# Moving two groups of tensors by 64 and 128 bytes in a two-layer graph network on one core

## The chip, the core and the metric

One core of a Trainium2 chip runs the whole kernel. The metric is the device time of one launch in microseconds (us); lower is better. TensorE (PE) runs at a granted clock of 1.2 or 2.4 GHz, and the profile gives it for each stretch.

## The reference

There are 625 nodes with 256 features each and 20625 edges, which are sorted by destination. Each edge has 256 features for layer 0 and 64 for layer 1.

```
def _L0_gnn_ref(node_feat, edge_feat, src, dst, ...):
    e = relu(edge_feat @ We1 + be1) @ We2 + be2
    msg = relu(node_feat[src] + e)
    out_h = segment_sum(msg, dst)
    return relu(((1 + eps) * node_feat + out_h) @ Wn1 + bn1) @ Wn2 + bn2
def _L1_gnn_ref(x, edge_index, edge_attr, ...):
    ei = concatenate([x[src], edge_attr], axis=-1)
    core = relu(ei @ W1 + b1) @ W2 + b2
    msg = sigmoid(ei @ Wg + bg) * core
    out = segment_sum(msg, dst) + x
    return layernorm(out) * gamma + beta
x = layernorm(x + layer0(x)); return layernorm(x + layer1(x))
```

We1 is 256 x 512 and We2 512 x 256: they are the two matrices of layer 0's message. W1 and Wg are 320 x 256, W2 is 256 x 256.

## The kernel before

The edges are worked off in 41 blocks of 512 (the last has 256), in four tiles of 128 edges. The order on each engine is written out by hand, with two steps in the body of a loop, and the engines meet at semaphores. There is no planner. The work of three blocks is in flight at any time: while PE multiplies block b by the first matrix, it multiplies block b - 1 by the second one, and scatters block b - 2.

Precision is kept by splitting. A float32 tensor is written as two tensors of the type float32r (a high part and the rest), and three products are summed: high by high, rest by high, high by rest. Both parts of a tensor have the same shape, and each part's size is a multiple of 256 bytes, so both parts begin at the same place modulo 256.

**Layer 0.** A block's features are loaded by SP into `raw`. ACT copies them into `xh` (L401) and POOL puts the rest into `xl` (L346). On PE, `h_mm` (L569) makes 24 matmuls of 512 columns a block: the stationary operand is a 128 x 128 piece of `we1`, the moving operand 512 columns of `xh` or `xl`. ACT evacuates into `hh` and `hf` (L430, L433), DVE makes the rest `hl` (L873). `z_mm` (L585) makes 48 matmuls of 256 columns a block: the stationary operand is a piece of `hh` or `hl`, the moving one a row of `we2`. POOL gathers the source nodes by indirect DMAs into `xg` (L337), DVE adds them (L882), and the message is split into three bf16 parts in `mf`, `rf` and `low`. The `scatter` (L553) multiplies these parts, as stationary operands, by 32 columns of `onehot`: 24 matmuls a block.

**Between the layers** lie the node matrices in plain float32: L641, L651 and L670. One such product has two MATMUL records. Matmuls of a tile of ones by itself (L604) fill waits on PE; `ones_f` is both the stationary and the moving operand there.

**Layer 1.** SP loads the split edge attributes into `xh`, both parts one above the other in the partitions. `u_mm` (L722, L723) makes 8 matmuls of 256 columns a block, with a piece of `xh` as the stationary operand and `wp_hi` or `wp` as the moving one. `th_mm` transposes the gathered rows of `xg` (L703, `ident` is the moving operand) and adds two matmuls of 512 columns to each half (L705, L707): here `wp_hi` and `wp` are stationary and `xh` moves. `c_tile` (L735) makes 24 matmuls of 256 columns, with `hh` and `hl` stationary and `w2` moving. The scatter follows as in layer 0.

**Where the tensors lie.** Each tensor takes one range of bytes, the same in every partition, and the tensors follow one another in the order of their `sb(...)` lines. In the kernel before, these begin at the following places modulo 256, and every piece that a matmul of these lines takes begins a multiple of 256 bytes further on:

| tensors | start modulo 256 |
|---|---|
| `raw`, `xh`, `xl`, `xg`, `mf_gate`, `rf`, `low`, `onehot` | 0 |
| `hh`, `hl` (behind the 64 bytes of `apart`) | 64 |
| `we1`, `we2`, `w2`, `wp_hi`, `wp`, `wn2`, `ident`, `ones_f` | 128 |

Of the kernel before, what the change touches and what calls it, by code (L numbers as in the profile page):

```python
# [32 lines left out]
P = 128  # L33
# [62 lines left out]
def gnn_two_layers(nc, x, xT, src, dst, dst_first, efT, eaT, We1, be1, We2, be2, Wn1, bn1, Wn2, bn2, eps,  # L96
                   W1, b1, W2, b2, Wg, bg, gamma, beta, out):
    with ExitStack() as ctx:
        def sb(name, shape, dt=F32):
            return ctx.enter_context(nc.sbuf_tensor(name, shape, dt))  # L100
# [14 lines left out]
        we2_raw = sb("we2_raw", [P, KH, D])  # L115
        w2_raw = sb("w2_raw", [P, KD, D])
        wp_raw = sb("wp_raw", [P, 2 * D])
        we1 = [sb(f"we1_{n}", [P, KD, HID], F32R) for n in "hl"]
        we2 = [sb(f"we2_{n}", [P, KH, D], F32R) for n in "hl"]
        w2 = [sb(f"w2_{n}", [P, KD, D], F32R) for n in "hl"]  # L120
        wp_hi = sb("wp_hi", [P, 2 * D], F32R)
# [21 lines left out]
        iota = sb("iota", [P, NWIN * WIN])  # L143


        raw = sb("raw", [P, 2, KD, BLK])
        xh = sb("xh", [P, 2, KD, BLK], F32R)
        xl = sb("xl", [P, 2, KD, BLK], F32R)
# [11 lines left out]
        r1T = xg[:, :, :, :].rearrange("p a t d -> p (a t d)")[:, 0:KH * NODES].rearrange("p (k n) -> p k n", k=KH)  # L160
        pt = mf_gate[0:NP, :, :, :, :].rearrange("p g a t d -> p (g a t d)")[:, 0:NT * 2 * D].rearrange("p (t d) -> p t d", t=NT)
        onehot = sb("onehot", [P, 2, TPB, WIN], BF16)
        sb("apart", [P, 16])
        hh = sb("hh", [P, 2, KH, BLK], F32R)
        hl = sb("hl", [P, 2, KH, BLK], F32R)
        hf = sb("hf", [P, 2, BLK])
# [972 lines left out]
```

## Time and profile before

| | |
|---|---|
| median of 3 runs | 847.84 us (847.27 to 848.01) |
| the profiled execution's own time | 847.31 us |
| its span, first to last instruction | 845.4 us |
| PE busy | 804.2 us, 95% of the span |
| mean granted clock of the span | 0.984 |

The rows below come from this one execution. A matmul's busy time contains its latency, and matmuls overlap, so the number to read is the step from one matmul's start to the next one's. The timeline prints starts to 0.01 us; a step of some nanoseconds is read over many matmuls. The profile writes f32 for float32r and for plain float32 alike.

### The profile page before, as it was taken

What the parts mean: (1) busy time and instruction counts of PE and PEld (TensorE: products, weight loads), DVE (VectorE), ACT (ScalarE), POOL (GpSimd) and SP (SyncE); (2) the same over time, 40 slices, a digit from 0 to 9 for tenths busy, and PEclk for the clock granted to TensorE, in tenths of its full rate; (3) what the DMA queues carried; (4) which work ended last, traced back from release to release, by engine and by line L of the source; (5) the groups of instructions that cost most, each with busy time, mean ns of one, the idle gap of its engine ahead of it and who ended that gap; (6) DMA issues with size and microseconds to landing.
All of it is one profiled execution on the core that took longest, in us unless ns stands there. A gap on an engine that the chain in (4) does not pass through costs nothing.

```text
span 845.4 us, 19982 instructions
## 1 busy us (share of the span) xinstructions
PE 804.2 (95%) x6958; PEld 733.4 (87%) x6958; DVE 638.3 (76%) x958; ACT 465.7 (55%) x731; POOL 489.9 (58%) x417
## 2 busy tenths in 40 slices
PE   7899999999999999999999998979999999999981
PEld 5789889988998899889988997779999999999981
DVE  5498777677667776776677664449999999999984
ACT  4376665666566656665666543225555555555531
POOL 3577666566656665666566630166676676666600
PEclk9999999999999999999999999989999999999996
DMA  4874433443344334433443220167776766666710
GB/s 155 263 223 138 137 106 101 134 136 102 104 136 136 106 102 133 136 102 104 136 136 106 73 66 24 61 197 203 215 207 199 215 205 199 205 198 206 214 30 31
DMA packets 63703, 120.11 MB, mean 142 GB/s; under 512 B 9980, under 2 KB 31590, under 8 KB 63671
## 3 DMA queue, kind: packets, MB, share of 16 engines
q0 software_dynamic: 20864, 63.89, 27.3%
q1 hardware_dynamic: 42374, 55.82, 21.4%
q8 instruction: 17, 0.28, 0.1%
q14 instruction: 16, 0.12, 0.0%
q10 hardware_dynamic: 432, 0.00, 0.0%
HBM read 106.50 MB, written 13.18 MB: 142 GB/s over the span
## 4 chain that ended last, share of the span: by engine, by line
PE 85%; DMA 5%; DVE 3%; issue 3%; POOL 1%; SPq 0%; ACT 0%; DVEq 0%; ACTq 0%; POOLq 0%
PE bank L585 26%; PE bank L569 13%; PE u_banks L569 12%; PE bank L735 12%; PE bank L553 6%; PE bank L703 4%; PE u_banks L722 3%; PE bank L705 2%; PE bank L707 2%; PE u_banks L723 2%; DMA xg<-ptab,src_all 1%; DMA be2b<-in_be 1%; POOL xg L337 1%; PE bank L604 1%; DMA xtab<-yn 1%
## 5 line engine op out<-in xcount | busy, mean ns | idle before, releaser
L337 POOL DMA_INDIRECT xg<-ptab,src_all x162 | 171.4, 1058 | 92.8 <-DVE mf_gate L997 42.1
L337 POOL DMA_INDIRECT xg<-xtab,src_all x162 | 170.7, 1054 | 56.5 <-issue 40.3
L585 PE MATMUL bank<-we_h,hh 128*128 128x256 f32 x648 | 181.3, 280 | 0.0
L585 PE MATMUL bank<-we_l,hh 128*128 128x256 f32 x648 | 181.1, 280 | 0.0
L585 PE MATMUL bank<-we_h,hl 128*128 128x256 f32 x648 | 180.8, 279 | 0.0
L346 POOL TENSOR_TENSOR xl<-raw,xh 128x1024 fp32r<-128x1024 f32 (+1 forms) x40 | 94.4, 2361 | 121.0 <-ACT xh L401 121.0
L873 DVE TENSOR_TENSOR hl<-hf,hh 128x512 fp32r<-128x512 f32 (+1 forms) x164 | 116.6, 714 | 60.3 <-ACT hf L433 60.0
L585 PEld LDWEIGHTS bank<-we_h,hh 128*128 128x128 f32 x648 | 121.7, 188 | 2.0 <-issue 0.4
L439 ACT ACTIVATE mf_gate<-mf_gate 128x512 f32<-128x512 f32 x81 | 51.2, 633 | 130.2 <-DVE mf_gate L882 128.4
L585 PEld LDWEIGHTS bank<-we_l,hh 128*128 128x128 f32 x648 | 121.4, 187 | 1.6
L585 PEld LDWEIGHTS bank<-we_h,hl 128*128 128x128 f32 x648 | 121.5, 188 | 0.0
L896 DVE TENSOR_TENSOR low<-rf 128x512 bf16<-128x512 f32 x81 | 106.6, 1316 | 0.1
L882 DVE TENSOR_TENSOR mf_gate<-bank,xg 128x512 f32<-128x512 f32 x81 | 55.9, 691 | 52.5 <-PE bank L585 50.8
L501 ACT ACTIVATE hh<-bank 128x512 fp32r<-128x512 f32 (+1 forms) x82 | 48.6, 593 | 80.2 <-PE bank L707 80.2
L890 DVE TENSOR_TENSOR rf<-mf_gate 128x512 f32<-128x512 f32 x81 | 71.1, 877 | 28.6 <-ACT mf_gate L439 28.6
L735 PE MATMUL bank<-w_h,hh 128*128 128x256 f32 x324 | 90.7, 280 | 0.4 <-ACT bank L510 0.4
L735 PE MATMUL bank<-w_l,hh 128*128 128x256 f32 x324 | 90.8, 280 | 0.0
L735 PE MATMUL bank<-w_h,hl 128*128 128x256 f32 x324 | 90.4, 279 | 0.0
L569 PE MATMUL bank<-xh,we_h 128*128 128x512 f32 (+1 forms) x164 | 68.9, 420 | 9.2 <-issue 3.7
L430 ACT ACTIVATE hh<-bank,be1c 128x512 fp32r<-128x512 f32 (+1 forms) x82 | 56.0, 683 | 37.1 <-PE bank L569 33.2
L510 ACT ACTIVATE bank<-b2b 128x512 f32<-128x512 f32 x81 | 48.7, 602 | 41.5 <-DVE mf_gate L1029 36.8
L569 PE MATMUL bank<-xl,we_h 128*128 128x512 f32 (+1 forms) x164 | 64.9, 396 | 0.0
(133 smaller groups left out, 2071.7 us busy)
## 6 DMA issues: line engine op xcount, KB each, us to landing
raw<-in_efT SPq DMA_DIRECT2D x40, 512.0 KB, 4.1
eparts<-ex SPq DMA_DIRECT2D x80, 128.0 KB
xh<-eparts SPq DMA_DIRECT2D x40, 256.0 KB
er<-in_eaT SPq DMA_DIRECT2D x80, 64.0 KB
xg<-xtab,src_all POOLq DMA_INDIRECT x162
xg<-ptab,src_all POOLq DMA_INDIRECT x162
ptab<-mf_gate SPq DMA_DIRECT2D x5, 250.0 KB
wn<-in_Wn SPq DMA_DIRECT2D x2, 512.0 KB
```

What stands on the lines that cost most here:

```text
L337: nc.gpsimd.indirect_dma_start(xg[:, q, t, 0:width], None, table, bass.IndirectOffsetOnAxis(ap=src_all[:, b * TPB + t:b * TPB + t + 1].bit ...
L346: nc.gpsimd.tensor_tensor(xl[:, q, :, 0:e], raw[:, q, :, 0:e], xh[:, q, :, 0:e].bitcast(F32), ALU.subtract).then_inc(L[0]["lo_done"], 1)
L430: nc.scalar.activation(hh[:, q, m, 0:e], bank[m][:, 0:e], ACT.Relu, bias=be1c[:, m:m + 1])
L439: nc.scalar.activation(mf[:, q, tiles, :], mf[:, q, tiles, :], ACT.Relu).then_inc(L[0]["relu_done"], 1)
L553: mm = nc.tensor.matmul(bank[6 + u][:, f * WIN:(f + 1) * WIN], part, onehot[:, u, t, :], start=(t == 0 and n == 0), stop=(t == tiles_of(b) ...
L569: mm = nc.tensor.matmul(bank[m][:, 0:e], we1[w][:, k, m * P:(m + 1) * P], v[:, q, k, 0:e], start=(n == 0), stop=(n == len(passes) - 1))
L585: mm = nc.tensor.matmul(bank[4 + c][:, (t % 2) * D:(t % 2 + 1) * D], v[:, q, k, t * P:(t + 1) * P], we2[w][:, k, :], start=(n == 0), stop= ...
L735: mm = nc.tensor.matmul(bank[4 + c][:, (t % 2) * D:(t % 2 + 1) * D], lhs, rhs, start=False, stop=(n == len(passes) - 1), skip_group_check= ...
L873: nc.vector.tensor_tensor(hl[:, q, m, 0:e], hf[:, m % 2, 0:e], hh[:, q, m, 0:e].bitcast(F32), ALU.subtract).then_inc(L[0]["hl_done"], 1)
L882: nc.vector.tensor_tensor(mf[:, q, 2 * c:2 * c + 2, :], bank[4 + c][:, :].rearrange("p (t d) -> p t d", t=2), xg[:, q, 2 * c:2 * c + 2, 0: ...
L890: nc.vector.tensor_tensor(rf[:, q, tiles, :], m, upper(m), ALU.subtract).then_inc(L[0]["rest_done"], 1)
L896: nc.vector.tensor_tensor(low[:, q, tiles, :], rf[:, q, tiles, :], upper(rf[:, q, tiles, :]), ALU.subtract).then_inc(L[0]["mp2_done"], 1)
```

## The change

Three tensors that nothing uses are declared, and one that was there grows. No instruction is added, removed or reordered.

```
+        sb("before_we1", [P, 16])
         we1 = [sb(f"we1_{n}", [P, KD, HID], F32R) for n in "hl"]
+        sb("behind_we1", [P, 48])
         we2 = [sb(f"we2_{n}", [P, KH, D], F32R) for n in "hl"]
...
+        sb("ahead", [P, 32])
         raw = sb("raw", [P, 2, KD, BLK])
         xh = sb("xh", [P, 2, KD, BLK], F32R)
         xl = sb("xl", [P, 2, KD, BLK], F32R)
...
-        sb("apart", [P, 16])
+        sb("apart", [P, 48])
         hh = sb("hh", [P, 2, KH, BLK], F32R)
```

One element is 4 bytes. `we1` moves by 64 bytes; all that stands from `we2` to `iota` moves by 64 + 192 = 256; all from `raw` to `onehot` moves by 256 + 128 = 384; `hh` and what follows moves by 384 + 128 = 512. Modulo 256, therefore, `we1` goes from 128 to 192, the group of `raw` to `onehot` goes from 0 to 128, and everything else stays.

## Rows read from the trace of the kernel before

**Rows 1.** The page: busy time, and slices of the span with the granted clock.

```profile
PE 804.2 (95%) x6958; PEld 733.4 (87%) x6958; DVE 638.3 (76%) x958; ACT 465.7 (55%) x731; POOL 489.9 (58%) x417
...
PEclk9999999999999999999999999989999999999996
```

**Rows 2.** The page: the chain that ended last, by engine.

```profile
PE 85%; DMA 5%; DVE 3%; issue 3%; POOL 1%; SPq 0%; ACT 0%; DVEq 0%; ACTq 0%; POOLq 0%
```

**Rows 3.** Busy time of each engine in a stretch of either layer.

```profile
97.00:480.00 383.00, 381.30 (x3031) 344.31 (x3030) 273.43 (x382) 240.25 (x380) 246.51 (x192) 1.00 0.42 119
590.00:820.00 230.00, 227.78 (x2462) 216.73 (x2461) 224.16 (x327) 123.92 (x180) 143.23 (x135) 1.00 0.66 194
```

**Rows 4.** Timeline of PE over one block of layer 0, and into the next.

```profile
301.87 0.40 PE L569 MATMUL bank<-xl,we_h 128*128 128x512 f32 x1
...
307.24 0.28 PE L585 MATMUL bank<-we_h,hh 128*128 128x256 f32 x1
...
312.77 0.28 PE L585 MATMUL bank<-we_h,hl 128*128 128x256 f32 x1
...
313.77 0.50 PE L569 MATMUL bank<-xh,we_h 128*128 128x512 f32 x1
314.10 0.39 PE L569 MATMUL bank<-xl,we_h 128*128 128x512 f32 x1
314.33 0.40 PE L569 MATMUL bank<-xh,we_l 128*128 128x512 f32 x1
...
314.81 0.40 PE L569 MATMUL bank<-xl,we_h 128*128 128x512 f32 x1
...
316.19 0.40 PE L569 MATMUL bank<-xl,we_h 128*128 128x512 f32 x1
```

**Rows 5.** Timeline of PE near the start: L569 at the lower clock, then the higher.

```profile
19.94 0.63 PE L569 MATMUL bank<-xh,we_h 128*128 128x512 f32 x1
...
22.50 0.63 PE L569 MATMUL bank<-xh,we_h 128*128 128x512 f32 x1
```

**Rows 6.** Timeline of PE between the layers: plain float32 matmuls, and ones by ones.

```profile
523.78 5.34 PE L651 MATMUL bank<-wn,xg 128*125 128x256 f32 x24
528.97 0.38 PE L661 MATMUL bank<-ident,x 125*128 125x125 f32 x2
...
543.03 9.09 PE L604 MATMUL bank<-ones_f 128*128 128x128 f32 x80
551.88 0.37 PE L722 MATMUL u_banks<-wp_hi,xh 128*128 128x256 f32 x1
```

**Rows 7.** Timeline of PE over parts of a block of layer 1.

```profile
640.55 0.48 PE L705 MATMUL bank<-xh,wp_hi 128*128 128x512 f32 x1
640.87 0.39 PE L707 MATMUL bank<-xh,wp 128*128 128x512 f32 x1
641.10 0.28 PE L735 MATMUL bank<-w_h,hh 128*128 128x256 f32 x1
...
643.81 0.28 PE L735 MATMUL bank<-w_h,hl 128*128 128x256 f32 x1
...
644.75 0.28 PE L723 MATMUL u_banks<-wp,xh 128*128 128x256 f32 x1
...
645.58 0.60 PE L703 MATMUL bank<-ident,xg 128*128 128x128 f32 x4
```

**Rows 8.** Timeline of POOL: the last gather for the block of L703 at 645.58.

```profile
640.84 0.96 POOL L337 DMA_INDIRECT xg<-ptab,src_all  x1 [0.30 <-issue]
```

**Rows 9.** Waits of POOL in the stretch of layer 0, by line.

```profile
L346 POOL TENSOR_TENSOR xl<-raw,xh 128x1024 fp32r<-128x1024 f32 x32 | 76.4, 2386 | 104.1 <-ACT xh L401 104.1
```

More of the change, by code:

```diff
@@ L117, in gnn_two_layers @@
         wp_raw = sb("wp_raw", [P, 2 * D])
+        sb("before_we1", [P, 16])
         we1 = [sb(f"we1_{n}", [P, KD, HID], F32R) for n in "hl"]
+        sb("behind_we1", [P, 48])
         we2 = [sb(f"we2_{n}", [P, KH, D], F32R) for n in "hl"]
@@ L143, in gnn_two_layers @@
         iota = sb("iota", [P, NWIN * WIN])
+        sb("ahead", [P, 32])
         raw = sb("raw", [P, 2, KD, BLK])
@@ L162, in gnn_two_layers @@
         onehot = sb("onehot", [P, 2, TPB, WIN], BF16)
-        sb("apart", [P, 16])
+        sb("apart", [P, 48])
         hh = sb("hh", [P, 2, KH, BLK], F32R)
```

## The prediction, made before the changed kernel was run

> **What bounds the kernel now.** I first read the busy times and the clock slices on the page: PE is busy for 95% of the span, and the granted clock is at its higher level, 2.4 GHz, in nearly every slice [rows 1]. The chain of work that ended last comes next: 85% of it is PE [rows 2]. Then the table of two stretches, one in either layer: PE is busy for 381.30 of 383.00 us in layer 0 and for 227.78 of 230.00 us in layer 1, while no other engine fills its stretch; DVE comes nearest, with 224.16 us in layer 1 [rows 3]. So the kernel ends when PE has got through its matmuls, and the question is how long a step from one matmul to the next takes.
>
> For that I read starts in the timeline. In layer 0, L569 goes from 301.87 to 307.24 us in 23 steps, which is 233.5 ns for 512 columns; L585 goes from 307.24 to 312.77 in 47 steps, 117.7 ns for 256 columns [rows 4]. In layer 1, L735 goes from 641.10 to 643.81 in 23 steps, 117.8 ns, and the lines of `u_mm` from 644.75 to 645.58 in 7 steps, 118.6 ns [rows 7]. At one column per cycle of 2.4 GHz, 512 columns are 213.3 ns and 256 are 106.7. Each of these steps is thus 9 to 11% over the columns.
>
> Three rows say what this excess is not. At the lower clock, 1.2 GHz, L569 takes 2.56 us for six steps [rows 5], 426.7 ns, which is the columns and nothing more. The plain float32 matmuls of L651 take 5.19 us for 24 steps, 216.3 ns [rows 6]; per record they take two cycles for each of 256 columns, 213.3 ns, and hardly anything more. So the excess belongs to reading one float32r column per cycle at the high clock. That could be a price of the stream by itself, or a meeting of the two reads that run side by side (the moving operand, and the next stationary piece), which would depend on where they begin. The second is supported by L569's own rows: between 314.33 and 314.81 two steps take 0.48 us, 240 ns each, and between 314.81 and 316.19 six take 1.38, 230 ns each [rows 4]. The same instruction on the same shapes has an upper and a lower level.
>
> **The change, part by part.** No instruction, wait or DMA is added, removed or moved past a queue. Only starts modulo 256 change. For each pair I write the start of the stationary operand less that of the moving one, modulo 256.
>
> `h_mm` (L569): before 128 - 0 = 128, after 192 - 128 = 64. It has 24 matmuls in each of 40 full blocks. The first in a block waits for its load (0.33 us from 313.77 to 314.10 [rows 4]), which I leave as it is; 23 x 40 = 920 steps remain. The cost of a new distance is not in this trace, so I bound it. At best the excess goes and the step is that of L651's 512 cycles, 216.3 ns: 920 x 17.2 ns = 15.8 us less. At worst a load no longer runs beside the stream: L705, whose following load comes late, takes 0.32 us where L707 takes 0.23 [rows 7], so 90 ns more a step and 82.8 us more in all. Between these I take the nearest value, the same line's own lower level for all steps: 233.5 - 230 = 3.5 ns, times 920 is 3.2 us less. The reason for a value on the faster side is that L585 and L735, the lines with the smallest excess per matmul, have the distance 64 - 128 = 192, which is 64 away from an equal start, as the new 64 is; 128 is the old distance of L569 and also of `u_mm`, which is 0.9 ns a step slower than L585 on the same 256 columns [rows 4, 7].
>
> `z_mm` (L585) and `c_tile` (L735): both operands keep their starts modulo 256. Zero; nothing has to hide it.
>
> `u_mm` (L722, L723) and `th_mm` (L705, L707): the distance goes from 128 to 0. There are 2 x 162 steps of the first and 2 x 82 of the second, 488 in all. The nearest pair with the distance 0 is a tile of ones by itself, L604: 9.09 us for 80, less some 0.28 us of the last one's latency, over 79 steps is 111.5 ns [rows 6]. It has 128 columns at two cycles, 106.7 ns, so an equal start costs 4.8 ns there, no more than other pairs pay, but not at one column per cycle. At best these steps lose the excess of `u_mm`, 118.6 - 106.7 = 11.9 ns, 5.8 us; at worst they pay the 90 ns of the late load, 43.9 us. I take zero, by L604's row.
>
> The transposes (L703) go from a distance of 128 to 0 too, and the node product L651 likewise. Both are in plain float32, of which L651's row shows no excess; zero for both. The scatter keeps a distance of 0, since both its operands move by the same 128.
>
> ACT, DVE and POOL read and write operands that begin 64 or 128 bytes later, and the DMAs into `raw`, `xh` and `xg` land 128 bytes later. Zero on the path: in layer 0, POOL waits for ACT for 104.1 us at L346 alone [rows 9], and in layer 1 the last gather of a block has been issued at 641.80 while PE begins to use it at 645.58 [rows 8, 7], 3.8 us for the landing. If that cover were gone, a landing later by 1 us in each of 41 blocks would cost 41 us; nothing in the rows points to it.
>
> The sum: 847.3 - 3.2 = **844.1 us** for an execution like the profiled one, which is 0.5 us under the median of the three runs, 847.84 us. The step that a faster PE meets next is DVE in layer 1, which has 2.6% left [rows 3]; the gain lies in layer 0, where DVE has 29%.
>
> **The rivals.**
>
> *Nothing changes.* The excess is a price of the stream by itself. For it: L585 and `u_mm` differ by 0.9 ns only, though their distances are 192 and 128, and the excess of L569 over 512 columns (20.2 ns) is about twice that of L585 over 256 (11.0 ns), although there is one load per matmul in both. Against it: L569's two levels. Time: 847.3 us. A page speaks for this rival: the Trainium skill, SBUF — State Buffer, section "Who interferes with whom", gives PE two independent read ports, one for the moving operand and one for the weights, and has PE wait on nobody; by that rule the sum is 847.3 us. The trace neither refutes nor shows it, since the two levels of L569 may have another cause.
>
> *The excess goes by half or more.* L569 falls halfway to L651's rate, 8.6 ns a step: 920 x 8.6 = 7.9 us, 839.4 us; all of it gives 831.5 us. For it: the half-rate rows prove that PE can read without the excess. Against it: L585, at a distance that mirrors the new one, still pays 11.0 ns.
>
> *Slower: equal starts collide in layer 1.* Place: `u_mm` and `th_mm`, whose two reads would begin at the same place modulo 256, while L569 gains nothing. Price: L569's swing between its levels, 10 ns, on 488 steps is 4.9 us: 852.2 us. For it: before, no pair that reads one float32r column per cycle has equal starts, so nothing vouches for it. Against it: L604. It decides from 1.7 us on, 3.5 ns a step; with the gain of 3.2 us in L569 it would need 10 ns a step.
>
> **How the numbers follow.** I give the forecast (L569 at its lower level, the rest unchanged) 0.43, nothing 0.30, the large gain 0.10, and the collision 0.17. The likeliest time is 844.1 us; its own range, from 2 to 6 ns a step, is 841.8 to 845.5. A measurement can tell 0.2%, 1.7 us, from no change. Faster by more than that are the forecast and the large gain, 0.53; within 0.2% is nothing, 0.30; slower is the collision, 0.17. For the range I reach to 836 us, which takes in the half gain and leaves out a chance of about 0.05 for the full one, and to 852.2 us, the collision at its nearest price, leaving out about 0.1 for a dearer one. That is wide because a distance not in this trace has no row of its own.
>
> **What would show each step.** In the timeline after, L569's 23 steps in a block of layer 0 take 5.29 us or less instead of 5.37. L585's and L735's steps stay at 117.7 and 117.8 ns; if they move, distance modulo 256 is not what counts. The `u_mm` steps stay near 118.6 ns; at 122 or more the collision is there. If every step is as before and the time within 1.7 us, the price is the stream's own. The prediction is wrong in its cause if the time changes while L569's steps do not, for instance because L703 begins to wait for the gathers.

## The result and the profile after

The changed kernel takes 0.9977 times as long as the one before (95% interval 0.9967 to 0.9988): medians of 846.18 and 848.81 us over 20 runs each. That is 0.23% less, where 0.55% less was forecast against that median of before; the sign was right, the size less than half. The profiled execution took 847.39 us, with a span of 845.6.

The page and the stretches first (columns as in [rows 1] and [rows 3]); the change adds three lines, so L569 is now L572, L585 is L588 and L735 is L738.

```profile
PE 805.8 (95%) x6958; PEld 733.4 (87%) x6958; DVE 636.9 (75%) x958; ACT 466.3 (55%) x731; POOL 491.6 (58%) x417
...
97.00:480.00 383.00, 381.20 (x3027) 343.80 (x3026) 273.39 (x382) 240.53 (x380) 245.81 (x192) 1.00 0.40 118
590.00:820.00 230.00, 227.51 (x2462) 215.81 (x2460) 224.97 (x328) 124.83 (x182) 146.16 (x136) 1.00 0.66 195
```

PE fills both stretches as before, so the steps have to be read. The timeline of PE over a block of layer 0 (`h_mm`, then `z_mm`) and over two blocks of `c_tile` in layer 1:

```profile
301.73 0.39 PE L572 MATMUL bank<-xl,we_h 128*128 128x512 f32 x1
...
307.10 0.28 PE L588 MATMUL bank<-we_h,hh 128*128 128x256 f32 x1
...
312.63 0.28 PE L588 MATMUL bank<-we_h,hl 128*128 128x256 f32 x1
...
636.72 0.28 PE L738 MATMUL bank<-w_h,hh 128*128 128x256 f32 x1
...
639.42 0.28 PE L738 MATMUL bank<-w_h,hl 128*128 128x256 f32 x1
...
643.15 0.28 PE L738 MATMUL bank<-w_h,hh 128*128 128x256 f32 x1
...
645.75 0.28 PE L738 MATMUL bank<-w_h,hl 128*128 128x256 f32 x1
```

`h_mm`: 5.37 us for 23 steps, 233.5 ns, exactly as in [rows 4]. `z_mm`: 5.53 for 47, 117.7 ns, as before. But `c_tile` has two kinds of blocks: 2.70 us for 23 steps in the first, 117.4 ns, and 2.60 in the second, 113.0 ns. Before, it took 2.71 [rows 7].

From here on a step is the mean over the starts inside a block, without the first, from the trace's starts in nanoseconds, and a line's step is the mean over its full blocks (those that a lower clock touched left out). By that, `c_tile` runs in 23 of 40 blocks at 113.3 ns a step and in 17 at 117.8, with no values between; before, all 40 ran at 117.8. The line's mean fell from 117.8 to 115.2: 2.6 ns x 23 x 40 is 2.4 us less. `h_mm` went from 232.8 to 233.3 ns, 0.5 us more. Together the steps give 1.9 us less, which is also what 0.23% comes to. That agreement is luck, because not all of it is time: the profiled executions took 847.31 us before and 847.39 after. Three stretches, each cut at the starts of the same matmuls in both kernels, show more: 31 blocks of layer 0, from the last full block of `h_mm` to the first of `c_tile`, and 35 blocks of layer 1. The first three lines are the kernel before, the others the changed one.

```profile
84.10:458.70 374.60, 372.76 (x2983) 336.62 (x2978) 267.21 (x374) 235.18 (x372) 240.99 (x187) 1.00 0.42 119
494.50:564.20 69.70, 62.70 (x431) 52.76 (x428) 30.54 (x68) 20.62 (x42) 15.60 (x15) 0.95 0.26 74
590.00:812.30 222.30, 221.34 (x2374) 210.62 (x2373) 216.46 (x313) 120.72 (x175) 143.23 (x135) 1.00 0.68 200
...
83.60:458.80 375.20, 373.26 (x2983) 336.67 (x2979) 267.76 (x374) 235.45 (x372) 240.74 (x187) 1.00 0.40 119
494.70:567.40 72.70, 64.32 (x429) 53.79 (x426) 30.96 (x68) 20.64 (x42) 17.35 (x16) 0.93 0.27 79
592.00:813.10 221.10, 219.92 (x2373) 208.75 (x2372) 216.07 (x314) 120.79 (x175) 144.47 (x135) 1.00 0.68 201
```

Layer 0 takes 0.6 us more, of which the steps of `h_mm` give 0.4. In the 35 blocks of layer 1 the steps of `c_tile` give 2.3 us, but the stretch is only 1.2 us shorter. Half goes to a wait: behind `u_mm`, PE waits for the gathered rows that it transposes. The same place in a block, before and after:

```profile
594.37 0.28 PE L723 MATMUL u_banks<-wp,xh 128*128 128x256 f32 x1
594.49 0.60 PE L703 MATMUL bank<-ident,xg 128*128 128x128 f32 x4
...
596.26 0.28 PE L726 MATMUL u_banks<-wp,xh 128*128 128x256 f32 x1
596.76 0.65 PE L706 MATMUL bank<-ident,xg 128*128 128x128 f32 x4 [0.22 <-DMA xg<-ptab,src_all]
```

This step is 0.12 us in most blocks. What goes beyond it adds up to 0.9 us in the 35 blocks before, in one block, and to 2.1 us in the changed kernel, in seven.

Between the layers the changed kernel's execution lost 3.0 us, at a mean granted clock of 0.93 in place of 0.95; the rest of the span (its start, the last blocks of layer 0, the first of layer 1 and the end) is 2.2 us shorter. The clock also bears on the 20 runs. Their mean granted clock is 0.9840; that of the 73 runs of the kernel before that were listed with their clocks beside the later experiments is 0.9818. At like clocks the changed kernel is faster on average by 1.4 us (0.982 and 0.983; 22 runs before, 4 after) and 0.8 us (0.984 and 0.985; 15 and 7 runs). So some 0.5 to 1.1 us of the 1.9 go with a higher clock, and whether the change brings that clock is not shown.

What gain the steps show thus came from the one layer-1 line whose operands keep their distance from each other, and none of it from the line that the forecast rested on.

### The profile page after: what moved, and what is told of

It reads as the page before. It is cut to its first block, busy times and chain, and to the rows that moved or that the text cites. A ratio compares the mean times of both kernels' runs of the same rounds, so it can differ in the third digit from the quotient of the medians.

```text
span 845.6 us, 19982 instructions
## 1 busy us (share of the span) xinstructions
PE 805.8 (95%) x6958; PEld 733.4 (87%) x6958; DVE 636.9 (75%) x958; ACT 466.3 (55%) x731; POOL 491.6 (58%) x417
## 4 chain that ended last, share of the span: by engine, by line
PE 86%; DVE 4%; DMA 3%; issue 3%; POOL 2%; SPq 0%; ACT 0%; DVEq 0%; ACTq 0%
PE bank L588 27%; PE bank L572 14%; PE u_banks L572 13%; PE bank L738 11%; PE bank L556 5%; PE bank L706 4%; PE u_banks L725 2%; PE bank L708 2%; PE bank L710 2%; PE u_banks L726 2%; POOL xg L340 2%; DMA xg<-ptab,src_all 2%; DMA be2b<-in_be 1%; PE bank L607 1%; PE u_banks L673 1%
## 5 line engine op out<-in xcount | busy, mean ns | idle before, releaser
L588 PE MATMUL bank<-we_h,hh 128*128 128x256 f32 x648 | 181.3, 280 | 0.0
L588 PE MATMUL bank<-we_l,hh 128*128 128x256 f32 x648 | 181.1, 279 | 0.0
L588 PE MATMUL bank<-we_h,hl 128*128 128x256 f32 x648 | 180.8, 279 | 0.0
L588 PEld LDWEIGHTS bank<-we_h,hh 128*128 128x128 f32 x648 | 121.7, 188 | 1.8
L588 PEld LDWEIGHTS bank<-we_l,hh 128*128 128x128 f32 x648 | 121.4, 187 | 1.7
L588 PEld LDWEIGHTS bank<-we_h,hl 128*128 128x128 f32 x648 | 121.6, 188 | 0.0
L899 DVE TENSOR_TENSOR low<-rf 128x512 bf16<-128x512 f32 x81 | 104.8, 1294 | 0.1
L738 PE MATMUL bank<-w_h,hh 128*128 128x256 f32 x324 | 90.1, 278 | 0.4 <-ACT bank L513 0.4
L738 PE MATMUL bank<-w_h,hl 128*128 128x256 f32 x324 | 89.9, 277 | 0.0
L738 PE MATMUL bank<-w_l,hh 128*128 128x256 f32 x324 | 89.9, 277 | 0.0
L572 PE MATMUL bank<-xh,we_h 128*128 128x512 f32 (+1 forms) x164 | 69.2, 422 | 7.9 <-issue 5.8
L572 PE MATMUL bank<-xh,we_l 128*128 128x512 f32 (+1 forms) x164 | 65.3, 398 | 0.0
```

The costliest lines, as they stand in the source:

```text
L572: mm = nc.tensor.matmul(bank[m][:, 0:e], we1[w][:, k, m * P:(m + 1) * P], v[:, q, k, 0:e], start=(n == 0), stop=(n == len(passes) - 1))
L588: mm = nc.tensor.matmul(bank[4 + c][:, (t % 2) * D:(t % 2 + 1) * D], v[:, q, k, t * P:(t + 1) * P], we2[w][:, k, :], start=(n == 0), stop= ...
L738: mm = nc.tensor.matmul(bank[4 + c][:, (t % 2) * D:(t % 2 + 1) * D], lhs, rhs, start=False, stop=(n == len(passes) - 1), skip_group_check= ...
L899: nc.vector.tensor_tensor(low[:, q, tiles, :], rf[:, q, tiles, :], upper(rf[:, q, tiles, :]), ALU.subtract).then_inc(L[0]["mp2_done"], 1)
```

## The experiments

The theory after the result: a chain of float32r matmuls has a step that depends on the **distance** of its two operands modulo 256, and a chain of 256 columns has two step levels, 113.3 and 117.8 ns, of which a whole block takes one, by how the chain ahead of it hands over (that last part stayed unproven). Rivals: the distance modulo 512 (`w2` moved by 256, `hh` by 512); the absolute place of `we1`; and chance in each execution.

All edits are to the kernel before, unless another is named; pads are float32 words in each partition.

**We1 alone, and the xh group alone.** Two halves of the change.

```
# e1: we1 64 bytes later
+        sb("before_we1", [P, 16])   # ahead of we1
+        sb("behind_we1", [P, 48])   # behind it
# e2: raw to onehot 128 bytes later
+        sb("ahead", [P, 32])        # ahead of raw
-        sb("apart", [P, 16])
+        sb("apart", [P, 48])
```

> Only the two parts of we1 begin 64 bytes later; everything behind them moves by 256 and keeps its start modulo 256, xh too. Theory A (the distance of xh from wp in layer 1, through the way in which th_mm hands over to c_tile, decides whether a block of c_tile runs at 117.8 or 113.3 ns a step): all 40 full blocks of c_tile at 117.8 ns, time as before within 1 us. Theory B (the start of c_tile's own operands modulo 512 decides): here their distance modulo 512 is as in the changed kernel (w2 moved by 256, hh by 256: as before in truth, so B too gives 117.8). Theory C (the levels fall by chance in each execution): some blocks at 113.3. For h_mm, distance 192 in place of 128: the step of 233.5 ns moves by less than 1 ns if the distance modulo 256 does not count there, as in the changed kernel.

> Only the group from raw to onehot begins 128 bytes later modulo 256; we1, we2, w2 and wp stay where they were. Theory A: about 24 of 40 blocks of c_tile at 113.3 ns, the others at 117.8, mean 115.3, as in the changed kernel, and 2.5 us less than before. Theory C: some blocks at 113.3 by chance, not the same share. If we1 were what brings the gain: all at 117.8 and no gain. h_mm with distance 0: 233 ns a step if the distance does not count there; 240 or more if equal starts collide.

Measured: each half alone is four times as good as both together. With `we1` alone the ratio is 0.9902 (0.9881 to 0.9922), 840.18 us; with the group alone 0.9899 (0.9881 to 0.9917), 840.41 us. The steps say most of why. With `we1` alone, in the timeline of PE over a block of layer 0:

```profile
296.53 0.40 PE L571 MATMUL bank<-xl,we_h 128*128 128x512 f32 x1
...
301.81 0.28 PE L587 MATMUL bank<-we_h,hh 128*128 128x256 f32 x1
...
307.14 0.28 PE L587 MATMUL bank<-we_h,hl 128*128 128x256 f32 x1
```

`h_mm` takes 5.28 us for its 23 steps, and over all blocks 229.2 ns a step: 3.6 ns less, 3.3 us in 920 steps. `z_mm` takes 5.33 us in place of 5.53; 36 of its 40 blocks run at 113.3 ns, though its operands did not move against each other. Its mean, 113.8, is 4.0 ns less over 1880 steps, 7.5 us. That sum of 10.8 us is somewhat over the 8.3 that the ratio gives; a second execution below has fewer of these blocks. Here the steps are time: 31 blocks of layer 0, cut as above, take 366.0 us in place of 374.6. `c_tile` stays at 117.8 in all. Theory A held for `c_tile`; my clause on `h_mm`, a move of less than 1 ns, missed.

With the group alone, `h_mm` has the distance 0 and 227.5 ns, 4.9 us less; `c_tile` has 23 of 40 blocks at 113.3, as in the changed kernel, 2.4 us less; `z_mm` has one. The sum, 7.3 us, is 0.86%, within the interval, but what `c_tile` gains is not time in this execution: the 35 blocks of layer 1 take 222.3 us as before, since the wait for the gathered rows grows from 0.9 to 3.3 us. The 4.9 us of `h_mm` stay; what makes up the rest of the 1% is open. This profiled execution, 845.95 us, was the slowest of its seven, and the mean granted clock of the seven is 0.9844. Equal starts do not collide in `h_mm`; at 512 columns they are the best seen.

**All of it by 256, and the changed kernel again.**

```
# e3: all starts modulo 256 as before; w2 256 and hh 512 bytes later, as in the changed kernel
+        sb("behind_we1", [P, 64])
-        sb("apart", [P, 16])
+        sb("apart", [P, 80])
```

> Every start modulo 256 is as before; we2, w2, wp and the group of raw move by 256 and hh, hl by 512, as in the changed kernel, so that the distances modulo 512 are those of the changed kernel. Theory A: all blocks of c_tile at 117.8 ns and the time as before. Theory B: c_tile at 113.3 ns in about 24 of 40 blocks and 2.5 us less than before.

> The changed kernel once more. Theory A: again about 24 of 40 blocks of c_tile at 113.3 ns, mean step 115 to 115.6 ns, and all of z_mm's full blocks at 117.8. Theory C: another share, perhaps none.

Moving by 256: ratio 1.0000 (0.9990 to 1.0011), `h_mm` 232.9, and `z_mm` and `c_tile` at 117.8 in all blocks. The rival of 512 is out. The changed kernel again: 19 of 40 blocks of `c_tile` at 113.3, none of `z_mm`; its 35 blocks of layer 1 take 221.8 us, 0.4 us less than before, with 2.0 us of the wait for the gathered rows. Chance alone is out as the cause, but the share moves by some blocks between executions.

**Distance or absolute place.**

```
# e5: we1 192 later, the group 128 later:  before_we1 48, behind_we1 16, ahead 32, apart 48
# e6: the group 192 later:                 ahead 48, apart 32
# e7: we1 and the group both 64 later:     before_we1 16, behind_we1 48, ahead 16, apart 64
# e8: hh and hl 64 later:                  apart 32
```

> we1 begins 192 bytes later and the group of raw 128 bytes later, so that h_mm has the distance 192 (as with we1 alone moved) and layer 1 has the distance 0 (as in the changed kernel). If h_mm's distance sets its own step and z_mm's level, and xh against wp sets c_tile's: h_mm at 229.2 ns, z_mm at 113.3 in about 36 of 40 blocks, c_tile at 115.4; the two gains add: 840.2 - 2.4 = 837.8 us. If the two interfere as in the changed kernel: 840 us or more.

> Only the group of raw moves, by 192: h_mm has the distance 128 - 192 = 192 modulo 256, th_mm 192 and u_mm 64. If distance is what counts: h_mm at 229.2 ns and z_mm at 113.8 as with we1 alone moved, though we1 stands where it was. th_mm with 192 may hand over to c_tile as h_mm does to z_mm: c_tile then at 113.3 ns in most blocks, 836 us; if not, at 117.8 and 840 us. If the absolute place of we1 counts: h_mm at 232.8 and 848 us.

> we1 and the group of raw both begin 64 bytes later: h_mm keeps its distance of 128, with we1 at the same place as in the run with we1 alone. If distance counts: h_mm at 232.8 ns and z_mm at 117.8, as before; c_tile, behind th_mm with a distance of 64, at 117.8 or with some blocks at 113.3; 845 to 848 us. If the place of we1 by itself counts: h_mm at 229.2, z_mm at 113.8, 840 us.

> Only hh and hl (and what follows) begin 64 bytes later, so that z_mm and c_tile have the distance 0 in place of 192; h_mm and th_mm are as before. If the two levels belong to the way a chain of 256-column matmuls is entered: the same two levels, perhaps in other blocks, 842 to 848 us. If a chain's own distance sets its levels: other steps than 113.3 and 117.8 ns for z_mm and c_tile, and a time up to 10 us either way. h_mm's 232.8 ns stays in both.

`h_mm` settles it: 229.2 and 229.3 ns in e5 and e6, the value of the distance 192, wherever the two tensors stand; 232.3 in e7, where both moved together and `we1` stands as in e1. The distance counts, the place does not. Time follows: e7 is at 1.0008 (0.9996 to 1.0020), with `c_tile` at 117.8 in all.

The levels of `z_mm` did not follow as I expected: 9 blocks of 40 at 113.3 in e5 and none in e6, with the same distance in `h_mm`. So e5 gives 0.9924 (0.9903 to 0.9946), 841.74 us, and e6 0.9962 (0.9947 to 0.9976), 845.49 us, where I had expected 837.8 us and at most 840 us if `h_mm`'s distance set `z_mm`'s level. `h_mm`'s distance alone does not bring `z_mm` to the lower level. In e6, `u_mm` has the distance 64 and falls from 118.3 to 115.5 ns, 0.8 us in 280 steps (116.1 in e7, where its distance is 192).

In e8 `z_mm` and `c_tile` have the distance 0. Their timeline, over a block of `z_mm`:

```profile
309.59 0.28 PE L585 MATMUL bank<-we_h,hh 128*128 128x256 f32 x1
...
315.22 0.28 PE L585 MATMUL bank<-we_h,hl 128*128 128x256 f32 x1
```

5.63 us for 47 steps: 119.9 ns in all 40 blocks, 119.6 for `c_tile`. The ratio is 1.0083 (1.0065 to 1.0100), the dearest move of this study. The distance that is best at 512 columns is the worst at 256; so a chain's own distance sets which levels it has.

**The hand-over.** While the last matmul of `h_mm` streams `xl`, the first piece of `hh` is loaded; that pair, `hh` against `xh` or `xl`, has a distance too: 64 before and in e1, 192 in the changed kernel, e2 and e5, 128 in e6.

```
# e9: we1 64 later as in e1, and wp_hi, wp 128 later:  + sb("before_wp", [P, 32]), + sb("behind_wp", [P, 32])
# e12: we1 128 later:  before_we1 32, behind_we1 32
# e11: e1 again
# e10: the order on PE in layer 0
                     if inside(b):
                         h_mm(b, q)
+                    if inside(b - 2):
+                        scatter(0, b - 2, q, gen)
                     if inside(b - 1):
                         z_mm(b - 1, 1 - q)
...
-                    if inside(b - 2):
-                        scatter(0, b - 2, q, gen)
```

> we1 begins 64 bytes later as in the best run so far, and wp_hi and wp 128 bytes later, so that layer 1 has the distance 0 of the changed kernel while xh stays at 0. If the pair in hand matters alone: h_mm 229.2, z_mm 113.8 as with we1 alone, c_tile 115.4 as in the changed kernel, 837.5 to 838 us. If c_tile's level comes from the pair at the hand-over (hh, the next stationary operand, against xh, the last moving one: 64 here and before, 192 in the changed kernel): c_tile stays at 117.8 or goes to 113.3 in nearly all blocks, but not the same half of them.

> Only we1 moves, by 128: h_mm has the distance 0, as in the run with xh alone, but xh stays at 0, and the hand-over pair hh against xh stays at 64. h_mm at 227.5 ns. If h_mm's own distance sets z_mm's level: z_mm at 117.7 as with xh alone, 843 us. If the hand-over pair sets it: z_mm at 113.8 as with we1 moved by 64, 835 us. c_tile at 117.8 in both.

> The kernel with we1 alone moved by 64, once more. If addresses fix the levels: z_mm at 113.3 in 30 to 40 of its 40 full blocks, h_mm at 229.2, c_tile at 117.8 in all. If each execution falls into its levels by chance: another share of z_mm, as low as none.

> The kernel before, with each block's scatter in layer 0 ahead of z_mm instead of behind it; no address changes. If the way a chain is entered decides its level: z_mm, now entered from the scatter's short bf16 matmuls, runs at another level than 117.8 ns in many blocks (113.3), 840 to 846 us. If its own distance decides: 117.8 in all blocks and 847 to 850 us.

e12, `h_mm` and `z_mm` over a block:

```profile
299.22 0.39 PE L571 MATMUL bank<-xl,we_h 128*128 128x512 f32 x1
...
304.46 0.28 PE L587 MATMUL bank<-we_h,hh 128*128 128x256 f32 x1
...
310.00 0.28 PE L587 MATMUL bank<-we_h,hl 128*128 128x256 f32 x1
```

5.24 us for 23 steps of `h_mm`, over all blocks 227.9 ns: the distance 0 again, with `xh` where it was before. But `z_mm` takes 5.54 us and stays at 117.8 in all 40 blocks, although its hand-over pair is that of e1. The ratio 0.9945 (0.9926 to 0.9963) is what `h_mm` alone gives, 4.5 us or 0.53%. So the hand-over pair by itself does not set the level either. e9 shows the same for `c_tile`: with the distance 0 in `th_mm` but a pair of 64, it has 8 blocks at 113.3, not the 23 of a pair of 192. There `z_mm` has 33; the ratio is 0.9910 (0.9894 to 0.9927), no better than e1. e1 again has 28 blocks of `z_mm` at 113.3, in 840.91 us.

e10 did not move the level: entered from the scatter, `z_mm` stays at 117.8 ns, so another entry need not mean another level. It takes 1.0100 (1.0079 to 1.0121), for a reason of its own, in PE's waits:

```profile
PE bank L553 <- DVE low L896: 11.4, 4, 5.2
```

The scatter of the first blocks waits for DVE 11.4 us in all (1.0 before), and PE's mean clock falls to 0.972.

**What c_tile's level hangs on, and the last distance.**

```
# e13: the changed kernel, and wp_hi, wp 128 later (th_mm back at 128):  before_wp 32, behind_wp 32
# e14: hh and hl 128 later:  apart 48
# e15: e14 and we1 64 later:  before_we1 16, behind_we1 48, apart 48
# e16: e14 again;  e17: e13 again
```

> The changed kernel with wp_hi and wp 128 bytes later, so that th_mm and u_mm go back to the distance 128 of before, while hh against xh at the hand-over keeps the 192 of the changed kernel. If c_tile's share of blocks at 113.3 ns needs the distance 0 in th_mm: 117.8 in all 40 blocks, and the changed kernel's 2.5 us of gain are gone. If the hand-over pair of 192 is enough: 113.3 in about 20 blocks.

> The kernel before with hh and hl 128 bytes later: z_mm and c_tile get the distance 64, which their 256-column chains have not had yet; h_mm and th_mm as before. If 64 is to 256 columns what 192 is (levels 113.3 and 117.8): 839 to 848 us by the share of the lower level. If it is like the distance 0: 119.8 ns in all blocks and 854 us.

> The same distance 64 for z_mm and c_tile, with we1 64 bytes later, so h_mm at 229.2 ns (distance 192) and a hand-over pair of 192. If z_mm's lower level needs its own distance to be 192: no block at 113.3 and 845 us or more. If h_mm's distance 192 brings it whatever z_mm's own distance is: 28 or more blocks at 113.3 and 840 us.

> The run with hh at the distance 64 from we2 and w2 once more. Its profiled execution was the slowest of ten, with 4 of 40 blocks of z_mm at 113.3 ns, and the steps account for 0.1% of the 0.4% measured. If shares differ between executions: an execution near the median of 845 us with some 20 blocks of z_mm or c_tile at the lower level. If the steps do not explain the time: again few blocks there, in an execution of about 845 us.

> The changed kernel with wp moved back to its old distance, once more. If th_mm's distance 0 is what lets c_tile into the lower level: again 0 to 2 of 40 blocks at 113.3 ns. If the first look was a chance: about 20.

With `th_mm` back at its old distance, a block of `c_tile` in e13:

```profile
636.41 0.28 PE L740 MATMUL bank<-w_h,hh 128*128 128x256 f32 x1
...
639.13 0.28 PE L740 MATMUL bank<-w_h,hl 128*128 128x256 f32 x1
```

2.72 us, and 113.3 ns in 1 block of 40, then in none of 40 in the second execution. So `c_tile`'s lower level, at its own distance of 192, hangs on the distance 0 of `wp_hi` and `wp` from `xh`; `u_mm` went back with `th_mm`, so which of the two it is was not separated. By time this is not resolved: 0.9983 (0.9964 to 1.0001) holds both no gain and the changed kernel's.

With the distance 64 in `z_mm` (e14, e15), its blocks have the two levels again, but hardly use the lower: 4 and 3 of 40 in the two executions of e14, none in e15 despite `h_mm` at 229.2 there. e15's ratio of 0.9968 (0.9953 to 0.9984) is `h_mm`'s 3.3 us. e14 is at 0.9960 (0.9948 to 0.9971), and its steps account for 0.1%. A second execution does not help: it took 849.18 us, with 3 blocks at the lower level, not an execution near the median of 844.96. That gap stays open.

The runs side by side; each distance is that of the stationary operand less the moving one, modulo 256, and the counts are blocks of 40 at 113.3 ns in one profile (two where it was run twice):

| run | h_mm | th_mm | z_mm, c_tile | hh less xh | h_mm, ns | z_mm low | c_tile low | ratio |
|---|---|---|---|---|---|---|---|---|
| before | 128 | 128 | 192 | 64 | 232.8 | 0 | 0 | 1 |
| changed | 64 | 0 | 192 | 192 | 233.3 | 1, 0 | 23, 19 | 0.9977 |
| e1 | 192 | 128 | 192 | 64 | 229.2 | 36, 28 | 0, 0 | 0.9902 |
| e2 | 0 | 0 | 192 | 192 | 227.5 | 1 | 23 | 0.9899 |
| e3 | 128 | 128 | 192 | 64 | 232.9 | 0 | 0 | 1.0000 |
| e5 | 192 | 0 | 192 | 192 | 229.2 | 9 | 23 | 0.9924 |
| e6 | 192 | 192 | 192 | 128 | 229.3 | 0 | 0 | 0.9962 |
| e7 | 128 | 64 | 192 | 0 | 232.3 | 0 | 0 | 1.0008 |
| e8 | 128 | 128 | 0 | 128 | 232.5 | all 119.9 | all 119.6 | 1.0083 |
| e9 | 192 | 0 | 192 | 64 | 229.2 | 33 | 8 | 0.9910 |
| e12 | 0 | 128 | 192 | 64 | 227.9 | 0 | 0 | 0.9945 |
| e13 | 64 | 128 | 192 | 192 | 233.3 | 0, 1 | 1, 0 | 0.9983 |
| e14 | 128 | 128 | 64 | 192 | 232.9 | 4, 3 | 0, 0 | 0.9960 |
| e15 | 192 | 128 | 64 | 192 | 229.2 | 0 | 1 | 0.9968 |

`z_mm` goes low in most blocks where three distances come together (192 in `h_mm`, 192 its own, 64 at the hand-over), and `c_tile` in about half where three others do (0 in `th_mm`, 192 its own, 192 at the hand-over). For `z_mm`, e12 takes away the first and e5 and e6 the third; its own distance was taken away only beside a hand-over pair of 192 (e15 against e5, 0 blocks in place of 9). For `c_tile`, e13 takes away the first and e9 the third; its own distance was never changed with the other two kept. A rule that would have named these ahead was not found.

e1 and e2 are faster than both kernels: about 1% below the one before and 0.75% below the changed one, each with half of the change.

## Why the prediction was right or wrong

- **PE's steps bound the kernel, and starts modulo 256 move them.** Right in layer 0, where DVE, ACT and POOL had room: 31 blocks take 8.6 us less in e1. In layer 1 only in part. The gathers, put at zero on the path, took back half or more of `c_tile`'s gain in two executions of the changed kernel, and all of it in e2. The prediction names this wait as one of its signs of being wrong.
- **The excess depends on where the two reads begin.** Right for a part of it, and shown: `h_mm` takes 227.5 to 233.3 ns with the distance alone. The rival that the stream pays all of it by itself is out, but at the best distance 14 ns over the 213.3 of the columns are left, in every run. By the Trainium skill, SBUF — State Buffer, section "Who interferes with whom", PE's two read ports are independent and PE waits on nobody; by that rule none of these moves would change a step. The measured steps differ from that, and the measurement decides. That the reads meet inside the memory is an inference; the trace shows only the steps.
- **`h_mm` falls to 230 ns at the distance 64.** This is the step that failed. I took 64 as 192 seen from the other side, since both are 64 from an equal start. The runs show 233.3 ns at 64 and 229.2 at 192: the sign of the distance matters. The forecast value was near that of 192, and in place of the term of 3.2 us less stands 0.5 us more.
- **The two levels of `h_mm` in [rows 4]** were the right sign to follow, but I read them as a choice between a good and a bad step within reach of this change. In that block the steps run from 228 to 241 ns in a pattern that comes back every seven steps; the 240 and the 230 ns are parts of this pattern, all at one distance.
- **`z_mm` and `c_tile` cost nothing, since their distance stays.** Wrong for `c_tile`, whose steps give 2.4 us. The prediction adds that if these steps move, the distance is not what counts; that sign was too hard, as `h_mm` shows in e1, e5, e6 and e7. The distance of a chain's own operands gives the levels that it can take (e8), and which of them a block takes changes with the distances ahead of it. That the time fell as forecast is therefore luck: it fell through `c_tile` and a higher clock, not through `h_mm`.
- **`u_mm` and `th_mm` at the distance 0: zero.** Right by size for `u_mm`, which went from 118.3 to 118.7 ns, 0.1 us in 280 steps. The slower rival, a collision there, did not happen; a cost at equal starts appears in `z_mm` and `c_tile` in e8, by 2 ns a step, not in the place that I named.

## What to carry to other kernels

When PE is the bound, read the step from start to start within a block and compare it with the columns at the granted clock; an excess of several per cent in a stream of one column per cycle can be in part an address matter; a pad of 64 bytes, with another behind it to keep the rest in place, was worth 1% of this kernel. Try each distance in a kernel by itself before adding two pads together: two moves that gain 1% each gave 0.23% together here. Read every chain's step after such a move, also of those that were not moved, since `z_mm` and `c_tile` changed their level here without a move of their own operands against each other. Then check that the steps are time: cut both traces at the same matmuls and compare the stretches, because a wait may take the gain back.

## What the runs showed of the hardware

- The chain `h_mm`, float32r matmuls of 512 columns at 2.4 GHz, steps by 227.5 to 227.9 ns where stationary and moving operand begin equal modulo 256, 229.2 where the stationary one is 192 ahead, 232.3 to 232.9 at 128, 233.3 at 64; 213.3 would be the columns alone.
- The chains `z_mm` and `c_tile`, with 256 columns (106.7 alone), have two levels, 113.3 and 117.8 ns, at the distance 192, and only a dear one, 119.6 to 119.9, at 0. A block of 24 or 48 matmuls keeps its level. The share of blocks at the lower one differs between two executions of one kernel: 36 and 28 of 40 in e1, 23 and 19 in the changed kernel.
- Moves of operands by multiples of 256 bytes changed nothing (e3): 1.0000 (0.9990 to 1.0011).
- A gain in steps is not always time: in the 35 blocks of layer 1, `c_tile`'s steps gave 2.3 us, and PE's wait for the gathers took back half (0.9 us before, 2.1 after).
